# Attention scores as pairs of 64-row matmuls, a new order of TensorE's work in the step, and a later bias add on GpSimd

**Profiler page.** The page is one execution under the profiler, slowest core; times in us unless marked ns, Lnnn a source line. Parts: engine busy times, 40 slices in busy tenths (PEclk is TensorE's granted clock), DMA queues, the critical chain, the costliest instruction groups (busy, mean ns, idle before and its releaser), DMA issues.

```text
span 1064.0 us, 19780 instructions
## 1 busy us (share of the span) xinstructions
PE 954.3 (90%) x6654; PEld 776.2 (73%) x6655; DVE 636.3 (60%) x1444; ACT 318.8 (30%) x634; POOL 361.9 (34%) x481
## 2 busy tenths in 40 slices
PE   2789998999999999999999976997999999999996
PEld 2578777778777877877787765997997655555553
DVE  5567776776767777676767644633442545544554
ACT  2234134134233413323342333433442111111110
POOL 4031331331233133133313230561002555665553
PEclk9899999999999999999999988998999999999999
DMA  5121231131221213122121204799212222222221
GB/s 159 31 41 31 81 71 31 41 71 30 53 55 34 65 39 69 30 50 58 30 60 40 61 19 125 189 162 255 74 49 80 78 90 79 84 83 90 79 84 36
DMA packets 67709, 76.72 MB, mean 72 GB/s; under 512 B 9873, under 2 KB 53586, under 8 KB 67666
## 3 DMA queue, kind: packets, MB, share of 16 engines
q1 hardware_dynamic: 59682, 55.64, 21.9%
q0 software_dynamic: 7984, 20.53, 6.7%
HBM read 45.79 MB, written 21.96 MB: 64 GB/s over the span
## 4 chain that ended last, share of the span: by engine, by line
PE 52%; DVE 15%; issue 14%; POOL 11%; ACT 3%; DMA 3%; SPq 1%; DVEq 0%; POOLq 0%; ACTq 0%
PE bank L1178 13%; PE bank L1179 11%; PE bank L1180 11%; PE bank L1223 4%; PE bank L1241 3%; DVE xm L717 3%; PE bank L1464 3%; POOL x2b L484 3%; PE bank L1220 2%; DMA x3t<-scratch_xt 2%; PE bank L1481 1%; DVE z L717 1%; POOL sx L489 1%; POOL hh L489 1%; ACT y2t_x L573 1%
## 5 line engine op out<-in xcount | busy, mean ns | idle before, releaser
L1464 PE MATMUL bank<-ew,qt 128*128 x312 | 140.5, 593 | 0.8 <-ACT qt L672 0.6
L812 DVE TENSOR_TENSOR st<-bank,cs 128x512 f32<-128x512 f32 x128 | 88.2, 690 | 70.7 <-PE bank L1180 69.9
L1464 PEld LDWEIGHTS bank<-ew,qt 128*128 128x128 f32 x312 | 56.2, 190 | 57.3 <-issue 57.3
L1178 PE MATMUL bank<-sx_hi,sgu_hi 128*128 128x256 f32 x256 | 75.7, 296 | 13.3 <-DVE act_x L985 8.4
L440 POOL TENSOR_TENSOR ht_lo<-ht_x,ht_hi 128x512 fp32r<-128x512 f32 x64 | 81.4, 1305 | 0.0
L1178 PE MATMUL bank<-y2t_hi,w_hi 128*128 128x256 f32 x256 | 75.6, 295 | 3.5 <-DVE y2t_lo L853 3.3
L1178 PE MATMUL bank<-w_hi,ht_hi 128*128 128x256 f32 x256 | 78.3, 306 | 0.0
L1481 PEld LDWEIGHTS bank<-ew,st 128*128 128x128 f32 x312 | 59.2, 190 | 25.9 <-issue 19.9
L1481 PE MATMUL bank<-ew,st 128*128 x312 | 73.8, 379 | 1.5 <-DVE st L1111 1.5
L1179 PE MATMUL bank<-sx_hi,sgu_lo 128*128 128x256 f32 x256 | 74.9, 293 | 0.0
L1180 PE MATMUL bank<-sx_lo,sgu_hi 128*128 128x256 f32 x256 | 74.8, 292 | 0.0
(11 more groups left out here) (212 smaller groups left out, 2544.9 us busy)
## 6 DMA issues: line engine op xcount, KB each, us to landing
qx<-q_hl SPq DMA_DIRECT2D x128, 64.0 KB, 2.4
xin<-in_L_attn_inputs SPq DMA_DIRECT2D x16, 256.0 KB, 2.7
xr<-in_L_attn_inputs SPq DMA_DIRECT2D x16, 256.0 KB, 3.3
scratch_hy<-hh SPq DMA_DIRECT2D x16, 256.0 KB, 2.2
scratch_xn<-xm SPq DMA_DIRECT2D x16, 256.0 KB, 2.6
scratch_xt<-x3t SPq DMA_DIRECT2D x16, 256.0 KB, 3.4
x3t<-scratch_xt SPq DMA_DIRECT2D x16, 256.0 KB, 4.9
ew<-in_L_ffn_rt_gate SPq DMA_DIRECT2D x8, 512.0 KB
```

The lines of the kernel that those rows point to most:

```text
L812: nc.vector.tensor_tensor(st[j % 4][:, :, :], (S0, S1)[j % 2][:, :].rearrange("p (h n) -> p h n", h=G), causal.rearrange("p (a n) -> p a n ...
L1178: mm(dst, a[0], b[0], start=start, stop=False)
L1464: ins = mm(bank[2 * par + a][:, :], xst[par][:, c, :], w[:, c, :], start=(c == 0), stop=(c == KC - 1))
```

**Timings so far.**

| what | value |
|---|---|
| time, median of three runs | 1059.0 us (1055.87 to 1060.51) |
| the profiled execution: its own time, its span | 1065.84 us, 1064.0 us |
| TensorE matmul busy, share of the span | 954.3 us, 90% |
| VectorE / ScalarE / GpSimd busy | 636.3 / 318.8 / 361.9 us |
| 100 us from 300 to 400: TensorE, VectorE busy, granted clock | 92.7 us, 71.6 us, 1.00 |
| one mask (VectorE, L812), x128 | 690 ns each |
| the same normalisation of x2 in two steps that follow each other | starts at 285.23 and at 322.67 us |
| that step on TensorE: the first score, the turn of z2 in the step after, its first w1 matmul | start at 296.04, 324.39 and 327.63 us |
| waits on VectorE's xm ahead of the turn of xm, 200 to 640 us | 11.8 us in 12 waits |

**Reference program.**

```python
phi_q = relu(q) + KERNEL_EPS
phi_k = relu(k) + KERNEL_EPS
kv  = cumsum(einsum('bshm,bshd->bshmd', phi_k, v), axis=1)
num = einsum('bshm,bshmd->bshd', phi_q, kv)
den = einsum('bshm,bshm->bsh', phi_q, cumsum(phi_k, axis=1))
x = einsum('bshm,hmd->bsd', num / den[..., None], wo) + inputs
y = layer_norm(x, ln2_scale, ln2_bias)
y = gelu(y @ w1 + b1) @ w2 + b2
return x + y
```

**Modification.** It makes the scores of 8 heads in one call with two banks: three pairs of matmuls, one on rows 0 to 63 into S0 and one on rows 64 to 127 into S1. The copy qx is half as long, and the count of score calls a step goes from 8 to 4. It moves the second half of the v projection and the end of the MLP's second layer (of step k-2) ahead of the turn of z2; moves the fourth part of w1 between the first two score calls; orders scores and attends anew; splits the second layer (w2) into smaller parts with waits of their own; and lets GpSimd's bias add (x2b) wait for z2.

```diff
         ew = at("ew", [P, E, EW], 0)
         wqkv, wo_p = pair("wqkv", [P, KC, 3 * D], 0)[:2], pair("wo", [P, KC, D], 12 * KB)[:2]
         w1_p, w2_p = pair("w1", [P, KC, MLP], 16 * KB)[:2], pair("w2", [P, MLP // P, D], 32 * KB)[:2]
-        qx = at("qx", [P, 2, 2, 2, 8, P], 48 * KB, R32)
+        qx = at("qx", [P, 2, 2, 2, G, P], 48 * KB, R32)
         ht_h, ht_l, ht_x = pair("ht", [P, MLP // P, STEP], 80 * KB)
 
         wqkv_raw, wo_raw = at("wqkv_raw", [P, KC, 3 * D], 80 * KB), at("wo_raw", [P, KC, D], 86 * KB)
...
 
                     hold(sp, s_["ql_done"], k + 1)
                     if late(k, 1):
-                        sp.wait_ge(s_["pe_sc"], 8 * k)
+                        sp.wait_ge(s_["pe_sc"], 4 * k)
                     for h in range(8):
                         r = slice(h * DH, (h + 1) * DH)
-                        sp.dma_start(qx[r, :, :, :, h, :].rearrange("p a g u n -> p (a g u) n").bitcast(F32),
+                        sp.dma_start(qx[r, :, :, :, h % G, :].rearrange("p a g u n -> p (a g u) n").bitcast(F32),
                                      q_hl[r, :, :, :].rearrange("p a g (u n) -> p (a g u) n", u=2).bitcast(F32)).then_inc(s_["expanded"], 16)
                 if ahead:
                     hold(sp, s_["lnx"], 6 * (k + 1))
...
             sp.wait_ge(s_["pe_log"], NS - 1)
             sh_load(0, 0)
             step(NS + 1, NS // 2, 1, False, False, True, False)
-            sp.wait_ge(s_["pe_sc"], 8 * NS)
+            sp.wait_ge(s_["pe_sc"], 4 * NS)
             sp.dma_start(sd_raw[:, :, :], shd.rearrange("(c p) n -> p c n", p=P)).then_inc(s_["sh_w"], 16)
 
             sp.wait_ge(s_["pe_y2t"], NS)
...
                         pool.wait_ge(s_["lny"], 14 * (k - 2) + 1)
                     if not late(k, 1):
                         pool.wait_ge(s_["w_load"], 16 * W_LOADS)
+                    pool.wait_ge(s_["lna"], 7 * k + 7)
                     nc.gpsimd.tensor_tensor(x2b[par][:, :, :], x2[:, :, :],
                                             b2_s[:, :].rearrange("p (a d) -> p a d", a=1).to_broadcast([P, 2, D]),
                                             ALU.add).then_inc(s_["x2b_done"], 1)
...
                 if f:
                     act.wait_ge(s_["pe_kt"], k + 1)
                     if late(k, 1):
-                        act.wait_ge(s_["pe_sc"], 8 * k)
+                        act.wait_ge(s_["pe_sc"], 4 * k)
                     nc.scalar.activation(kt_h[:, :, :], two(R2), ACT.Copy).then_inc(s_["kt_done"], 1)
                     if not late(k, 1):
                         split_hi(w1_p[0][:, :, :], w1_raw[:, :, :])
...
 
             def mask(k, j):
 
-                dve.wait_ge(s_["pe_sc"], 8 * k + j + 1)
+                dve.wait_ge(s_["pe_sc"], 4 * k + j // 2 + 1)
                 if late(k, 1) or j >= 4:
                     dve.wait_ge(s_["pe_av"], 8 * k + j - 3)
                 nc.vector.tensor_tensor(st[j % 4][:, :, :], (S0, S1)[j % 2][:, :].rearrange("p (h n) -> p h n", h=G),
...
             def tile(a, c, u):
                 return a[:, c, u * P:(u + 1) * P]
 
-            def score(k, j):
-
-                u, q = divmod(j, 4)
-                g = q // 2
-                if late(k, 1) or j >= 2:
-                    pe.wait_ge(s_["masks"], 8 * k + j - 1)
-                mm3((S0, S1)[j % 2][:, :], both(kt, g, tok(u)),
-                    [qx[:, a, g, u, 4 * (q % 2):4 * (q % 2) + 4, :].rearrange("p h n -> p (h n)") for a in range(2)]
-                    ).then_inc(s_["pe_sc"], 1)
+            def score(k, i):
+
+                u, g = divmod(i, 2)
+                if late(k, 1) or i:
+                    pe.wait_ge(s_["masks"], 8 * k + 2 * i)
+                for n, (part, a) in enumerate(((kt_h, 0), (kt_l, 0), (kt_h, 1))):
+                    for b, bk in enumerate((S0, S1)):
+                        r = slice(b * 64, (b + 1) * 64)
+                        ins = mm(bk[:, :], part[r, g, tok(u)], qx[r, a, g, u, :, :].rearrange("p h n -> p (h n)"),
+                                 start=(n == 0), stop=(n == 2))
+                ins.then_inc(s_["pe_sc"], 1)
 
             def attend(k, j, b):
 
...
 
             TAIL = 6
 
+            def w1_part(k, j, f):
+                if j == 0 and f:
+                    pe.wait_ge(s_["vx_done"], k + 1)
+                if j == 2 and f:
+                    pe.wait_ge(s_["kl_done"], k + 1)
+                if j == 3:
+                    pe.wait_ge(s_["gelu"], 4 * (k - 1) + 1)
+                for a in range(2):
+                    n = 2 * j + a
+                    for c in range(KC):
+                        ins = mm3(two((R0, R1, R2, R0)[j])[:, a, :], both(w1_p, c, tok(n)), both(y2, c, every),
+                                  c == 0, c == KC - 1)
+                ins.then_inc(s_["pe_w1"], 1)
+
+            def w2_first(k, blocks):
+                for n in blocks:
+                    pe.wait_ge(s_["htl_done"], 4 * (k - 1) + n // 2 + 1)
+                    w2_part(0, (n,))
+
             def w2_part(u, blocks):
                 for n in blocks:
                     ins = mm3(two(X)[:, u, :], both(ht, n, tok(u)), both(w2_p, n, every), n == 0, n == MLP // P - 1)
...
                     kv(1, R2, 0)
                     kv(1, R2, 1).then_inc(s_["pe_k"], 1)
                     kv(2, R0, 0)
+                    kv(2, R0, 1).then_inc(s_["pe_v"], 1)
+                if f and b:
+                    w2_part(1, range(TAIL, MLP // P)).then_inc(s_["pe_w2"], 1)
                 if m:
                     pe.wait_ge(s_["lna"], 7 * k)
                     pe.wait_ge(s_["qt_done"], k + 1) if f else pe.wait_ge(s_["al_done"], k)
                     turn(two(R1), z2).then_inc(s_["pe_y2t"], 1)
                 if f:
-                    kv(2, R0, 1).then_inc(s_["pe_v"], 1)
                     pe.wait_ge(s_["kk_done"], k + 1)
                     turn(two(R2), kk).then_inc(s_["pe_kt"], 1)
-                if b:
+                if b and not f:
                     w2_part(1, range(TAIL, MLP // P)).then_inc(s_["pe_w2"], 1)
                 if f:
                     pe.wait_ge(s_["vx_done"], k + 1)
...
                     pe.wait_ge(s_["y2l_done"], k)
                     if not late(k, 2):
                         pe.wait_ge(s_["w_lo"], 3)
-                    for j in range(4):
-                        if j == 0 and f:
-                            pe.wait_ge(s_["vx_done"], k + 1)
-                        if j == 2 and f:
-                            pe.wait_ge(s_["kl_done"], k + 1)
-                        if j == 3:
-                            pe.wait_ge(s_["gelu"], 4 * (k - 1) + 1)
-                        for a in range(2):
-                            n = 2 * j + a
-                            for c in range(KC):
-                                ins = mm3(two((R0, R1, R2, R0)[j])[:, a, :], both(w1_p, c, tok(n)), both(y2, c, every),
-                                          c == 0, c == KC - 1)
-                        ins.then_inc(s_["pe_w1"], 1)
+                    for j in range(3 if f else 4):
+                        w1_part(k, j, f)
                 def x3_turn():
                     pe.wait_ge(s_["lny"], 14 * (k - 1))
                     if m:
...
                     pe.wait_ge(s_["expanded"], 128 * (k + 1))
                     pe.wait_ge(s_["kl_done"], k + 1)
                     score(k, 0)
+                    if m:
+                        w1_part(k, 3, f)
                     score(k, 1)
+                    attend(k, 0, b)
+                    attend(k, 1, b)
+                    score(k, 2)
+                    attend(k, 2, b)
+                    attend(k, 3, b)
                     update(k, 1, b)
+                    score(k, 3)
+                    attend(k, 4, b)
+                    attend(k, 5, b)
+                    if b:
+                        x3_turn()
+                    attend(k, 6, b)
+                    attend(k, 7, b)
                 def logits():
                     pe.wait_ge(s_["x3t_done"], k - 1)
                     for c in range(KC):
...
                     logits()
                     logits_turn(k)
                 if f:
-                    attend(k, 0, b)
-                    for j in range(2, 8):
-                        score(k, j)
-                        attend(k, j - 1, b)
-                        if j == 6 and b:
-                            x3_turn()
-                        if j == 7 and b:
-                            logits()
+                    if b:
+                        logits()
                     otr(k, 0, m)
-                    attend(k, 7, b)
                 if m:
                     if f:
                         pe.wait_ge(s_["o_done"], 2 * k + 1)
-                    pe.wait_ge(s_["htl_done"], 4 * k)
                     if not late(k, 2):
                         pe.wait_ge(s_["w_lo"], 4)
-                    w2_part(0, range(8))
+                    w2_first(k, range(4 if f else 8))
+                if f:
+                    otr(k, 1, m)
```

(9 more changed lines are left out.)

**Outcome.** The edit saved 2.6% of the run time.

| | before | new |
|---|---|---|
| time, median | 1058.7 us | 1031.5 us (1026.31 to 1034.5) |
| ratio, 95% interval | | 0.9738 (0.9701 to 0.9776) |
| profiled execution: its time, its span | 1065.84, 1064.0 us | 1034.5, 1032.5 us |
| a steady step, z2 to z2 (mean of 8) | 37.40 us | 36.18 us |

The change took off 27.2 us, where 36 were forecast. From the z2 of step 0 to that of step 15 the two profiled executions differ by 24.5 us (565.1 to 540.5). 15 steady steps would give 18; two early steps were long before (38.8 and 40.5 us), with a wait for x1t_lo and a slower clock among the causes, and 36.6 and 36.9 after. The other 7 us of the two spans lie in the parts that the change does not touch, where single executions differ by some us.

What follows compares the result with a forecast made beforehand. It took TensorE to bound the 16 attention steps of 37.4 us (busy 92.7 of 100 us); its terms were summed to about -2.5 us a step, less some in the first two: -36 us, so 1023 us, range 1007 to 1045.

Steps and rivals of the forecast that it cites:

- Scores, forecast at 2.5 us a step less: Score matmuls on TensorE, 5.6 us a step: side-by-side row halves save 2.8, less about 0.3 for imperfect overlap.
- the sum's price of matmuls around the scores: TensorE's other matmuls in an attention step: the sum had no term for them becoming slower beside half-row scores.
- 1.5 us a step of new waits for masks: Score pairs wait until both banks are masked, 2 x 0.69 us plus VectorE's end work; two attends fill only 1.3.
- The turn of xm stopped waiting: The turn of xm, in its new place in TensorE's order, no longer waits: 1.0 us a step back.
- The further 0.6 us "back": Later attend and logits work no longer stands between in the new order: about 0.6 us a step back.
- the wait for z2 would only move to y2: Moved matmuls fill z2's 1.4 us wait, but are missing before w1, which needs y2 3.2 us after the turn.
- The hold, forecast at 0.2 us a step at best: Holding GpSimd's bias add frees 0.9 us of VectorE at z2, mostly hidden by the later turn: -0.2 at best.

**Why the prediction was right in its direction, and where its sum was off.**

The main cause of the 27.2 us is the row pairs, in an order that gives TensorE other matmuls to do while the masks are made. With full-row scores put back alone the new kernel took 1062.6 us and not 1031.5. With the two parts around z2 undone (the matmuls that the change moved ahead of z2's turn put back, and the bias add not held), pairs and the new order took 1035.9 us against 1057.2 beside it, or 21 of the 27 us, and a steady step fell from 37.40 to 36.06 us. The two parts around z2 together gave the other 4.4 (1035.9 to 1031.5), and not in the steady steps, which they made 0.12 us longer (36.06 to 36.18): in the profiled executions the gain lies in the first and the fourth step (36.6 and 39.0 us, then 34.7 and 36.9), in part by the granted clock (0.96 and 1.00 in the fourth).

Pairs and order belong together. Without pairs the new order and the moved matmuls cost time: with them and the held bias add the kernel took 1062.6 us, with the held bias add alone 1043.1 (the moved matmuls alone cost 12.7 with the pairs, so not all of the 19.5 need be the order's). And pairs put into the old order, most attends right behind their score, took 1079.1 us against 1058.9, about half of that loss at a lower granted clock. How much a better placement of the pairs in the old order would give stays open.

- Scores, forecast at 2.5 us a step less: right. Two score calls of 0.80 us became one of 0.90; with the two that stood back to back, 6.2 us a step became 3.6, 2.6 less. The forecast went from 5.6 to 3.1: it left out, before and after, what a score call loses next to matmuls of another shape, and this fell out of the difference. The pair's matmuls run side by side, 0.23 us a pair as for one full matmul. TensorEngine Tiling (Array Packing), section Key Properties, in the Trainium skill says that different tiles can load weights and multiply in parallel. The trace agrees, with those 0.23 us.
- The step that failed was the sum's price of matmuls around the scores, taken as unchanged. It measured about 1.2 us a step more: the matmul on sx, the running state, 0.42 us and not 0.31 in seven of eight attends (0.77), the state update 0.66 and not 0.46, the fourth part of w1, now between two scores, 1.72 where twelve steady matmuls are 1.44. Ahead of the weights for sx the trace shows a gap that no other engine explains. With full-row scores the matmul on sx took 0.31 us behind them and still 0.42 behind the 32-column matmuls of an attend, so it is the change of shape that costs. Key Properties on the same page of the Trainium skill says that a change of tiling mode drains TensorE. The trace agrees, at about 0.11 us on the matmul behind such a change.
- A term that was too large: 1.5 us a step of new waits for masks. Measured were 0.56 us, one wait a step, at the third score call. The second has the fourth part of w1 ahead of it and the fourth the state update, which the forecast had not counted, and two attends fill 1.56 us and not 1.3.
- To it comes 0.34 us a step for av, the attention's result, ahead of its turn (0.51 and not 0.17), which was not in the sum.
- The turn of xm stopped waiting, 1.0 us, as forecast. The further 0.6 us "back" from later attend and logits work has nothing in the traces to answer to it.
- That the wait for z2 would only move to y2 was right: 1.14 us a step for z2 (17.2 us in 12 waits, without the longest of 4.7) and 0.27 for y2 became 1.57 for y2 (18.8 us in 12). It was more costly than "moves" says, once z2 comes early. The chain from z2's turn to y2 takes 3.2 us, and the moved matmuls were what filled it. With them put back and the bias add still held, the kernel took 1018.8 us, 12.7 less than the new kernel.
- The hold, forecast at 0.2 us a step at best in the new order, was right: without it the new kernel took 1032.4 us, 1.0 more, and its steady step was the same (36.17 us). But on the kernel before, the hold alone gave 1043.1 us, 15.8 less. The move ahead of z2 hid what it earned. SBUF — State Buffer, section Who interferes with whom, in the Trainium skill says of the VectorE operation that is slowed that in a mode with two ports it and a GpSimd operation exclude each other for a whole instruction. The trace agrees in kind: z2 took 1.67 us beside the bias add, 0.73 without.

The prediction's own terms (-2.5, +1.5, -1.0, -0.6, -0.2) add up to -2.8 us a step; it went on with -2.5. The terms that the traces show for a steady step: -2.6 scores, +1.2 around changes of shape, +0.6 masks, +0.3 av, -1.0 xm, +0.2 z2 and y2, which is -1.3; measured -1.22 (37.40 to 36.18). So the total was half of what was forecast a step, and that the forecast time came as near as it did (1023 and 1031.5 us) is in part luck: 16 such steps are 20 us, some early steps were shortened by more, and how much of the remaining 7 us is the change's, and not the difference of single executions, stays open.

**What to carry to other kernels.**

Half-row matmuls in pairs took 0.90 us for three pairs where the two full calls took 1.60, but this pays only if both banks can be masked while TensorE has something else to do. Every change of shape has a price here, which speaks for calls of one shape in groups; no run tried a coarser grouping. Filling a wait with matmuls that were filling the next one gained nothing a steady step here (36.06 to 36.17 us) and cost 12.7 us once the first wait was gone: look at the whole chain up to the next product before moving work ahead of a wait. Where a GpSimd operation with no hurry runs beside a VectorE one that TensorE waits for, hold it back first; it was one line, worth 15.8 us on the kernel before and 17.1 on the pairs with the turn of z2 in its old place.

**What the runs showed of the hardware.**

- 512-column matmuls on rows 0 to 63 and 64 to 127 into two banks run side by side: 0.23 us a pair, and 0.90 us for three pairs against 1.60 for two calls between attends.
- A full matmul behind matmuls on parts of the array, of rows or of columns, takes 0.11 us longer (0.42 and not 0.31).
- A normalisation on VectorE (two of 128x256, from SBUF to SBUF) takes 0.73 us alone and 1.67 beside a GpSimd add, while the add takes 1.27 beside it and 1.67 beside what follows. The same kind of operation for xm took 2.26 us before and 2.74 after, both beside GpSimd's ht_lo; that one was left as it is. The masks, from PSUM, kept 0.69 us beside GpSimd's work.
